# A four-layer graph network: one-hots turned on TensorE in the attention over targets, and 64 raw features gathered in the attention over sources

**Trace summary.** One profiled execution on the slowest core, in us unless ns is written; L12 is line 12 of the kernel. 1 busy time (PEld: TensorE's weight loads), 2 busy tenths in 40 slices (PEclk: granted clock), 3 DMA queues, 4 the chain that ended last, 5 costly groups with the idle time before them and its releaser, 6 DMA issues. The chain is left out here.

```text
span 25654.3 us, 556495 instructions
## 1 busy us (share of the span) xinstructions
PE 19085.9 (74%) x100300; PEld 12086.3 (47%) x100301; DVE 16571.8 (65%) x59093; ACT 6762.4 (26%) x22440; POOL 16256.9 (63%) x16941
## 2 busy tenths in 40 slices
PE   3578888888888859999999987888888863333334
PEld 1244444444444435555555654666666633333332
DVE  4878888888888864444444556777777654444444
ACT  0033333333333322222222213444444311111111
POOL 0067777777777727777777643666666617777772
PEclk7755555555555555555555557999999855555555
DMA  7032332222233423333333365888888823333332
GB/s 300 5 62 57 57 57 57 57 57 57 57 57 57 57 37 75 76 75 76 75 75 76 70 51 95 132 131 131 129 132 132 117 35 59 59 59 59 59 59 22
DMA packets 3333220, 1984.04 MB, mean 77 GB/s; under 512 B 2469132, under 2 KB 2942196, under 8 KB 3325904
## 3 DMA queue, kind: packets, MB, share of 16 engines
q1 hardware_dynamic: 2735346, 1137.99, 22.6%
q0 software_dynamic: 597808, 845.34, 20.4%
HBM read 1667.63 MB, written 342.49 MB: 78 GB/s over the span
## 5 line engine op out<-in xcount | busy, mean ns | idle before, releaser
L861 POOL DMA_INDIRECT H<-tab,t_idx x3520 | 3405.6, 967 | 2300.0 <-DMA t_ea<-eap 1227.6
L1212 POOL DMA_INDIRECT H<-tab,a_rs x3520 | 3374.7, 959 | 1965.0 <-issue 1193.7
L1571 POOL DMA_INDIRECT H<-tab,m_idx x3520 | 3350.1, 952 | 1654.6 <-issue 1014.7
L1751 POOL DMA_INDIRECT g_G<-tab,g_rs x3232 | 3054.1, 945 | 1520.4 <-issue 944.5
L1495 POOL DMA_INDIRECT rec<-PT,posi x3125 | 3059.9, 979 | 1460.2 <-issue 1224.4
L1817 PE MATMUL g_ps_a<-g_zr,g_oh 128*128 128x64 f32 x6464 | 1586.4, 427 | 2620.3 <-ACT g_zr L1801 2011.6
L1817 PEld LDWEIGHTS g_ps_a<-g_zr,g_oh 128*128 128x128 f32 x6464 | 1438.7, 327 | 2768.6 <-issue 1903.5
L919 DVE CUSTOM_DVE_ANT_0 t_junk<-t_ps_lb,t_pen 128x512 bf16<-128x512 f32 x3520 | 2292.3, 689 | 555.9 <-PE t_ps_lb L1007 257.3
L1007 PE MATMUL t_ps_lb<-t_lgT,t_sel 4*128 4x512 bf16 x3520 | 1894.7, 603 | 498.5 <-DVE t_gm L919 468.6
L1671 PEld LDWEIGHTS m_ps_a<-m_Sx,H 128*128 128x128 f32 x7040 | 1565.6, 327 | 1416.0 <-issue 1415.3
L1035 PEld LDWEIGHTS t_ps_a<-t_V,H 128*128 128x128 f32 x7040 | 1567.5, 328 | 1367.1 <-issue 1367.1
(11 more groups left out here) (344 smaller groups left out, 37049.3 us busy)
## 6 DMA issues: line engine op xcount, KB each, us to landing
a_rs<-rec SPq DMA_DIRECT2D x880, 164.0 KB
rec<-H SPq DMA_DIRECT2D x46, 3116.0 KB
g_rs<-rec SPq DMA_DIRECT2D x3232, 41.0 KB
t_row<-key SPq DMA_DIRECT2D x880, 128.0 KB
m_row<-key SPq DMA_DIRECT2D x880, 128.0 KB
H<-startp SPq DMA_DIRECT2D x880, 128.0 KB
a_row<-keyc SPq DMA_DIRECT2D x880, 128.0 KB
PT<-in_ea SPq DMA_DIRECT2D x625, 160.0 KB
```

The source lines that it names most:

```text
L861: pool.indirect_dma_start(G[:, k, t, :], None, table, bass.IndirectOffsetOnAxis(ap=idx[:, k, t, :], axis=0)).then_inc(s_g[k], 16)
L1212: pool.indirect_dma_start(G[:, k % SLOTS, t, 0:R], None, tab2, bass.IndirectOffsetOnAxis(ap=rs[:, k, t, 1:2], axis=0)).then_inc(s_g[k % SL ...
L1571: pool.indirect_dma_start(G[:, k, t, :], None, tab1, bass.IndirectOffsetOnAxis(ap=idx[:, k, t, :], axis=0)).then_inc(s_g[k], 16)
L1751: pool.indirect_dma_start(G[:, k, t, :], None, tab3, bass.IndirectOffsetOnAxis(ap=rs[:, k, t, 1:2], axis=0)).then_inc(s_g[k], 16)
```

**Starting point.**

| | before |
|---|---|
| median of three runs | 25,825.76 us (25,818.92 to 25,836.37) |
| the profiled execution's own time | 25,656.45 us |
| its span | 25,654.3 us |
| busy: PE, DVE, ACT, POOL | 74%, 65%, 26%, 63% |
| mean granted clock of TensorE | 0.60 |
| HBM read and written | 1667.63 MB, 342.49 MB |

**Computes.**

```python
# layer 0: attention over the edges of a target, 4 heads of 16
xl, xr, e = x @ W_l + b_l, x @ W_r + b_r, edge_attr @ W_e
g = leaky_relu(xl[src] + xr[dst] + e, 0.2)
logits = einsum('ehc,hc->eh', g, att)
ex = exp(logits - segment_max(logits, dst)[dst])
out = segment_sum(xl[src] * (ex / segment_sum(ex, dst)[dst])[..., None], dst)

# layer 2: attention over the edges of a source, then a gated update
lin_x = x @ W_lin.T + b_lin
feat = concatenate([x[src], edge_weights, x[dst]], axis=1)
scores = relu(feat @ W_att1.T + b_att1) @ W_att2.T + b_att2
e = exp(scores - segment_max(scores, src)[src])
msg = segment_sum((e / segment_sum(e, src)[src])[:, None] * lin_x[dst], src)
gi, gh = x @ W_ih.T + b_ih, msg @ W_hh.T + b_hh     # r, z, n from both
new_h = (1 - z) * n + z * msg
```

**Change tried.** In the attention over targets the key row is no longer loaded. DVE makes the four one-hots by edge in bf16; TensorE turns them, and ACT copies them from PSUM as one-hots by node, forms the penalty and copies the first ones to f32. Scores and new maxima are split into a high and a low bf16 part, so the maxima go to the edges in eight matmuls, not four.

In the attention over sources 64 features are gathered from the stored layer input into eight slots. They are turned together with a column of ones and the 16 edge features, and one matmul a tile makes the gathered part of the scores in PSUM. DVE reads the scores from PSUM directly. The node sums are of raw features, and the value weights are folded into the gates' weights in `finish_gru`, with one more 64-column block there. The third layer's gathered table is no longer made. In the sort the stores of the tile rows move from the SP queue to the ACT queue.

```diff
 # sort
-                        sp.wait_ge(s_ti, c + 1)
+                        act.wait_ge(s_ti, c + 1)
-                            sp.dma_start(tiles[o:o + 1, a:b], ti[0:1, c % 2, o, 0:b - a]).then_inc(s_tst[c % 2], 16)
+                            act.dma_start(tiles[o:o + 1, a:b], ti[0:1, c % 2, o, 0:b - a]).then_inc(s_tst[c % 2], 16)
...
 # attention over targets: SP
-                            sp.dma_start(row[:, k, :], key16[bass.ds(e, GE)].partition_broadcast(P)).then_inc(s_ld[k], 16)
...
 # DVE
-                            dve.tensor_scalar(ohN[:, k], row[:, k], base_node[:, 0, bass.ds(g, 1)], pcol[:], ALU.subtract, ALU.is_equal).then_inc(s_ohN, 1)
                             dve.wait_ge(s_lo, g + 1)
-                            at_least(dve, s_acc, g - SLOTS + 1)
+                            at_least(dve, s_ohT, g - 1)
+                            at_least(dve, s_oh32, g - 1)
                             for t in range(T):
-                                ins = dve.tensor_scalar(oh[:, k, t, :], iota_b[:], lo[:, t:t + 1], None, ALU.is_equal)
+                                ins = dve.tensor_scalar(ohb[:, q, t, :], iota_b[:], lo[:, t:t + 1], None, ALU.is_equal)
...
+                        def split(g, k, r):
+                            dve.wait_ge(s_lp0, g + 1)
+                            dve.tensor_tensor(lgp[:, :, 1, :], lg[:, k % 2], lgp[:, :, 0, :], ALU.subtract).then_inc(s_lp, 1)
...
                             dve.tensor_tensor(mn[:], m_old, gm[:], ALU.max).then_inc(s_mn, 1)
                             dve.wait_ge(s_mn, g + 1)
+                            at_least(dve, s_me, g)
+                            dve.tensor_copy(mnp[:, 0], mn[:]).then_inc(s_mh, 1)
...
                             dve.tensor_tensor(m_old, mn[:], mn[:], ALU.max).then_inc(s_mb, 1)
+                            dve.wait_ge(s_mh, g + 1)
+                            dve.tensor_tensor(mnp[:, 1], mn[:], mnp[:, 0], ALU.subtract).then_inc(s_ml, 1)
...
                             stage(scores, 0, NG, *at)
-                            stage(onehots, -2, NG, *at)
+                            stage(onehot, -2, NG, *at)
...
+                            stage(split, 0, NG, *at)
                             stage(maxima, 1, NG, *at)
...
 # PE
                         def turn(g, k, r):
+                            pe.wait_ge(s_oh, g + 1)
+                            at_least(pe, s_pen, g)
+                            for t in range(T):
+                                mm = pe.transpose(ps_oh[:, t, :], ohb[:, q, t, :], identb[:])
+                            mm.then_inc(s_ohT, 1)
...
-                            pe.wait_ge(s_hi, g + 1)
+                            pe.wait_ge(s_lp, g + 1)
...
-                            pe.wait_ge(s_mn, g + 1)
+                            pe.wait_ge(s_mh, g + 1)
+                            pe.wait_ge(s_ml, g + 1)
                             at_least(pe, s_d0, g)
                             for t in range(T):
-                                mm = pe.matmul(ps_m[:, t * heads:(t + 1) * heads], tile_of(ohN[:, k], t), mn[:], start=True, stop=True)
+                                for i in range(2):
+                                    mm = pe.matmul(ps_m[:, t * heads:(t + 1) * heads], ohN[:, k, t, :], mnp[:, i], start=(i == 0), stop=(i == 1))
...
 # ACT (last in its order)
+                        def copies(g, k, r):
+                            act.wait_ge(s_ohT, g + 1)
+                            act.copy(ohN[:, k], ps_oh[:, 0:T]).then_inc(s_ohN, 1)
+                            act.activation(pen[:, k], ps_oh[:, 0:T], ACT.Copy, bias=-BIG, scale=BIG).then_inc(s_pen, 1)
+                            act.copy(oh[:, k], ohb[:, q]).then_inc(s_oh32, 1)
...
-                            act.copy(lgT[:].rearrange("h (p t) -> h t p", t=T), ps_lT[0:heads, 0:GE].rearrange("h (t p) -> h t p", t=T)).then_inc(s_lTc, 1)
+                            act.copy(lgT[:], ps_lT[0:2 * heads, 0:T * P]).then_inc(s_lTc, 1)
...
 # attention over sources: POOL
-                                pool.indirect_dma_start(G[:, k % SLOTS, t, 0:R], None, tab2,
+                                pool.indirect_dma_start(G[:, k, t, 0:D], None, tab3,
...
 # DVE
-                            dve.tensor_tensor(z[:].rearrange("p (b t) c -> p b t c", b=2),
-                                              ps_z[:, :, 0:tpb * width].rearrange("p b (t c) -> p b t c", t=tpb),
-                                              G[:, k % SLOTS, :, 0:width].rearrange("p (b t) c -> p b t c", b=2), ALU.add).then_inc(s_act, 1)
...
-                                ins = dve.scalar_tensor_tensor(z[:, t, :], z[:, t, :], 0.0, att, ALU.max, ALU.mult, accum_out=ss[:, t:t + 1])
-                            ins.then_inc(s_sum, 1)
+                                ins = dve.scalar_tensor_tensor(z[:, t, :], zv[t // tpb][:, t % tpb, :], 0.0, att, ALU.max, ALU.mult, accum_out=ss[:, t:t + 1])
+                                if t % tpb == tpb - 1:
+                                    ins.then_inc(s_sum, 1)
...
 # PE; turn moves from after feature_rows (two groups ahead) to the end of the order (three ahead)
-                            pe.transpose(ps_ea[0:T * DE, 0:P], ea[:, k % SLOTS], ident[:]).then_inc(s_eaP, 1)
+                            for t in range(T):
+                                mm = pe.transpose(ps_t[0:GW, t * P:(t + 1) * P], G[:, k, t, :], ident[:])
+                            mm.then_inc(s_t, 1)
...
-                            at_least(pe, s_act, g)
                             for b in range(2):
-                                pe.matmul(ps_z[:, b, 0:tpb * width], eaT[:, k % 2], w[:, b * tpb:(b + 1) * tpb, :].rearrange("p t c -> p (t c)"),
-                                          start=True, stop=False)
+                                at_least(pe, s_sum, g * 2 - 1 + b)
+                                for t in range(b * tpb, (b + 1) * tpb):
+                                    pe.matmul(zv[b][:, t % tpb, :], gT[:, k % 2, t * P:(t + 1) * P], w[:], start=(t % tpb == 0), stop=False)
...
 # finish_gru
+                        pe.matmul(ps_w[:, 0, 0:4 * D], lT[:], wm[:], start=True, stop=True).then_inc(s_lm, 1)
...
-                            pe.matmul(ps_w[:, k, 0:4 * D], hmT[:, k], w[:], start=True, stop=False)
+                            pe.matmul(ps_w[:, k], hmT[:, k], w[:], start=True, stop=False)
...
-        target_attention()
+        attention(0, 0, tab0, HEADS, D, w_e, D)
...
-        node_tables(2, wtab2, 2 * ATT + D, ATT + D, tab2)
+        node_tables(2, wtab2[:, ATT + D:2 * ATT + D], ATT, 0, None)
```

More of the change, by code:

```diff
@@ L710, in body @@
                             sp.dma_start(table[bass.ds(b * P, P), :], staged[:, k, :]).then_inc(s_out[k], 16)
-                        steps(sp, NB, body, 2)
-                        for k in range(2):
-                            sp.wait_ge(s_out[k], 16 * (NB // 2))
+                        if n_gather:
+                            steps(sp, NB, body, 2)
+                            for k in range(2):
+                                sp.wait_ge(s_out[k], 16 * (NB // 2))
+                        else:
+                            sp.wait_ge(s_w, 16)
                     @block.vector
@@ L767, in _, with attention @@
                         steps(act, NB, body, 2)
-        def target_attention():
-            table, heads, width, n_val, order = tab0, HEADS, D, D, 0
+        def attention(layer, order, table, heads, width, we, n_val):
             R = table.shape[1]
-            PT = PT1
+            PT = PT2 if layer == 2 else PT1
             VC = n_val // heads + 1
-            att = rows[:, ROWS["att"]]
+            v0 = R - n_val
+            banks = 1 if T * width <= 512 else 2
+            tpb = T // banks
+            att = rows[:, ROWS["att"]] if layer == 0 else rows[:, ROWS["w_att2"]]
@@ L787, in target_attention @@
[L787 to L790, removed]
+                if layer == 0:
+                    key = sbl("key", [P, SLOTS, T, 1], I32)
+                    idx = sbl("idx", [P, SLOTS, T, 1], I32)
+                    ea = sbl("ea", [P, SLOTS, T, DE])
+                    n_loads = 3
+                else:
+                    rs = sbl("rs", [P, SLOTS, T, REC], I32)
+                    key, idx = rs[:, :, :, 0:1], rs[:, :, :, 1:2]
+                    ea_in = rs[:].bitcast(F32)[:, :, :, EA16:EA16 + DE]
+                    ea = sbl("ea", [P, SLOTS, T, DE])
+                    n_loads = 1
@@ L791, in target_attention @@
+                if layer == 0:
+                    G, oh, Gv = in_place_of_h(ctx, (f"G{layer}", SLOTS, R), (f"oh{layer}", SLOTS, P), (f"Gv{layer}", SLOTS, R))
+                else:
+                    G, oh = in_place_of_h(ctx, (f"G{layer}", SLOTS, R), (f"oh{layer}", SLOTS, P))
+                    Gv = G
+                s_kept = seml("gathered_kept")
                 lo = sbl("lo", [P, T])
-                ohN = sbl("ohN", [P, SLOTS, GE], BF16)
-                pen = sbl("pen", [P, 2, GE], BF16)
```

(96 more changed lines are left out.)

274 lines of the change are left out of this document (155 added, 119 removed).

**Forecast.** The prediction took the target loop to close over PE (TensorE) and summed 25826 + 530 (targets) - 180 (sources) - 100 (tables, stores, gates) = 26076 us; it predicted 26,075 us, range 25,450 to 26,650.

**Outcome.** Run time went down by 4.0%.

| | before | after |
|---|---|---|
| median of four runs each | 25,822.34 us | 24,790.82 us (24,786.44 to 24,795.03) |
| ratio, 95% interval | | 0.9601 (0.9584 to 0.9617) |
| the profiled execution's span | 25,654.3 us | 24,793.3 us |
| busy: PE, DVE, ACT, POOL | 74%, 65%, 26%, 63% | 77%, 64%, 29%, 65% |
| HBM read | 1667.63 MB | 1292.82 MB |

The account below looks back on a forecast made before the run.

Parts of the forecast that it names:

- the failing step: Target loop: it closes over PE, so DVE's relief buys nothing and the change adds 0.6 us a group, +530 us.
- the way that the prediction drew: Target loop over PE: node sums, edge features, turned scores, spreads, DVE's last two maxima, edge maxima, turns, first spreads.
- the term forecast as 530: Target loop: about 0.9 us of PE work and 0.3 us of DVE steps, half from waits; 880 x 0.6 us.
- The four turns: Target loop: PE gains four turns of a one-hot, priced like the turns of the scores at 0.59 us a group.
- Four more maxima matmuls: Target loop: PE gains four more maxima matmuls, priced at 0.29 us.
- The prediction's own contrary case: Target loop closes over DVE and stays level, source loop sheds 0.56 us: about 25,230 us; faster given 0.28.
- The forecast, -180 us: Source loop: losing the 0.76 us addition and PE's 0.56 us wait, less added turns, nets -0.2 us a group.
- DMA ended little of the waiting: Source loop: gathers shrink from 832 to 256 bytes a row, but DMA was said to end little of the waiting.
- May give 100 us back: Third layer's narrower tables and tile stores on another queue, with wider gates costing some: -100 us in the sum.

**Why the prediction was wrong.**

The forecast was +250 us; the kernel became 1032 us faster (861 us between the two profiled executions). Three parts of the change made it so: 409 us in the attention over sources, 218 in the attention over targets, 197 in the sort. The largest miss, about 750 of the 1282 us between forecast and result, is the attention over targets.

**Targets: the failing step.** The prediction said that this loop closes over TensorE, that the relief of DVE therefore buys nothing, and that turns and split scores add 0.6 us a group, 530 us. The stage fell by 218 us instead. The added work does cost time; but the wait that DVE lost was worth more. Before, DVE wrote the f32 one-hots of a group into a slot that the node sums of four groups earlier had to leave first, and 0.60 us a group of idle DVE stood there. Behind the one-hots, in DVE's order, came the maxima, and behind these TensorE's spreads, which need the PSUM that the maxima free. So the loop ran through both engines: node sums on TensorE, one-hots and maxima on DVE, spreads on TensorE. After the change DVE writes bf16 one-hots into another buffer and ACT copies them into the old slot, off this way. What is left is the way that the prediction drew: TensorE's own work with DVE's last two maxima between its spreads and its edge maxima. TensorE's only wait of any size there is 1.19 us a group for DVE's new maxima, where before it also stood 0.53 us in front of its spreads for DVE's first two. The step that failed was to take that way for the loop of before as well, and so to price the end of DVE's wait at nothing. With that one wait put back, and all else of the change kept, the stage took 8136 us instead of 7580, 556 us more, 0.63 us a group. Against the 7798 us of before, the change with the wait is thus 338 us slower; that is what all else in this loop cost on balance with the wait in place, and the nearest that was measured to the term forecast as 530. That DVE has less to do (the dropped 128x512 comparison, cheaper one-hots) does not explain the gain by itself, as it has less to do in this run too.

**Targets: the sizes.** The four turns were priced right (0.59 us a group). Four more maxima matmuls were priced at 0.29 us like the first four, but all eight together took 0.35. The key rows took 0.86 us instead of 0.97; their one-hots now lie tile by tile and not interleaved, which may be why, but was not tried alone. ACT's copy of the turned scores also got shorter, 0.58 us instead of 1.32, but no wait of TensorE in this stretch is put down to ACT in either kernel. The prediction's own contrary case, a loop over DVE whose relief pays, came nearer to the mechanism; but it too saw no gain in this loop, which ran over both engines.

**Sources: right sign, wrong mechanism.** The forecast, -180 us, gave the gain to the addition that DVE lost and to TensorE's wait for it, and said of the gathers that DMA ended little of the waiting. That was a misreading: of the 213.6 us in 3000 that DVE stood idle in front of that addition, DMA ended 166.9, 0.31 us a group. Gathering 64 columns instead of 208, alone, took 200 us off the stage (4982 to 4782), and 0.9% off the kernel. Taking away the addition alone made the stage 148 us longer: the addition of 0.76 us had also been what freed PSUM for TensorE's next matmuls, and without it TensorE waits for the scores of all four tiles, 0.81 us a group instead of 0.56. With both the stage took 4884 us; with the turn moved to the end of TensorE's order, where it fills a part of that wait (0.71 us a group to 0.63), 4786. The last 212 us down to 4573 come from the rest of the change in this loop, above all the features' matmul in its new form and the eight slots of gathered rows, which were not separated; how much each gave stays open. Freeing PSUM by halves, which is part of the change, brings nothing that ends up in the time of the finished kernel: with one release of all four tiles the stage took 4565 us.

**Sources: what set the end was missed.** No term of the sum was GpSimd's. Its four gathers of a group take 0.95 us each with 0.31 us between them, 5.03 us, and 5.03 us is the mean interval of a group after the change. Before, 5.55 us hid that floor. With three gathers a group the stage took 4202 us, 371 less, at 4.71 us a group, so the gathers of GpSimd set the pace after the change, and TensorE's relief below 5.03 us buys nothing. The Trainium skill, Perfetto Trace Analysis, section "DMA Instruction — SWDGE (GPSIMD)", says that the end shown for such an instruction is the end of writing descriptors and not of the transfer. The traces agree: a gather lasts 0.96 us on GpSimd with 832 bytes a row and 0.95 us with 256.

**The rest: mis-sized.** "May give 100 us back" stood for the sort, the tables and the gates. The sort alone gave 197 us: one DVE wait of 210.2 us, for a small store queued behind 47 stores of the record table on the same queue; with only the small stores moved to another queue, the kernel went from 25,688 to 25,476 us. The stretch with the third layer's smaller table fell by 50 us, the one with the wider gates rose by 38.

**What to carry to other kernels.**

A wait on a slot that is about to be written again can hold a loop together although each engine has room; look in the engine's order for what stands behind the wait, and price its removal by putting it alone back. An operation that only copies or adds out of PSUM may be the release that another engine waits for, so removing it has to be priced together with the new release. Before counting a gain in a stage, add up the issue times of its gathers on GpSimd with their gaps: that sum is a floor which no other engine's relief goes below.

**What the runs showed of the hardware that was not expected.**

The time of a gather on GpSimd hardly depended on the width of the row (0.96 us with 832 bytes, 0.95 us with 256), while the transfers behind it did end groups late: with narrow rows DVE's wait for them fell from 166.9 to 39.5 us in 3000 us.

Where TensorE is faster than the gathers, it pauses, and a pause can cost it the clock. Engines by stretch of the kernel after, in steps of 5 us (busy us and instructions of PE, PEld, DVE, ACT and POOL, then the granted clock as a share of 2.4 GHz, the DMA share and GB/s):
```profile
17215.00:17220.00 5.00, 4.93 (x51) 4.26 (x48) 4.05 (x21) 2.61 (x11) 3.77 (x5) 1.00 0.73 53
17220.00:17225.00 5.00, 1.40 (x14) 1.20 (x13) 2.92 (x18) 1.27 (x6) 3.78 (x5) 0.89 0.80 68
17225.00:17230.00 5.00, 4.52 (x19) 4.15 (x20) 0.00 (x0) 1.45 (x5) 3.78 (x5) 0.50 0.71 103
17230.00:17235.00 5.00, 5.00 (x52) 4.84 (x51) 3.82 (x19) 2.58 (x11) 3.78 (x5) 0.93 0.48 76
```
And the timeline of the kernel after, in front of that pause and at its end (start, duration, engine, operation, idle before):
```profile
17216.73 0.62 PE L1408 MATMUL a_ps_t<-ident,H 128*81 128x128 f32 x4
...
17225.48 1.11 PE L1408 MATMUL a_ps_t<-ident,H 128*81 128x128 f32 x4 [4.02 <-issue]
```
TensorE stood for 4.02 us in front of the turns that take the gathered rows. The profile names no releaser; ACT's two copies that these turns also wait for had ended by 17,218.9 us, which leaves the gathers. In the next row the granted clock was 0.50, 1.2 GHz, and the four turns took 1.11 us, against 0.62 us in the group before. The kernel in which the features' matmuls wait for all four scores at once, whose quiet groups are longer (4.91 us, nearer to GpSimd's 5.03), had a granted clock of 0.99 from 16,000 to 19,500 us where the kernel after had 0.97, and took as long for the stage (4565 and 4573 us): where the gathers set the pace, the lost clock cost no time. The Trainium skill, TensorE: Matmul & The Clock Gate, section "HAM oscillation — how this bites in real kernels", tells of the same: a kernel whose TensorE waits for DMA between short stretches of work gets the lower clock at the start of each; the rows above agree for this pause.
